# One block for the mixing and the expert phase, with expert 0's start beside the last two batches

## The chip, the cores and the metric

The kernel runs on one core of one Trainium2 chip. The metric is the device time of one execution in microseconds (us), as the median of several runs. The engines are named as in the profile: PE is TensorE's matmul stream and PEld its weight loads, DVE is VectorE, ACT is ScalarE, POOL is GpSimd, SP is SyncE, which here only issues DMAs. L1424 is line 1424 of the kernel.

## The reference, cut to what matters

The input x is 64 batches of 512 tokens of 512 numbers. All is fp32.

```python
x = x + tanh(g_xattn) * (rmsnorm(layernorm(x)) * g_res @ W_in + b_in + depool(rmsnorm(ctx)))   # "mixing"
logits = layernorm(x) @ router_w.T + router_b
top_vals, top_ids = top_k(logits, 2)                      # softmax over the two gives weights
for e in range(8):                                        # at most 1024 tokens per expert (CAPACITY)
    xin = layernorm(x)[tokens of e]                       # the first 1024 tokens that chose e
    a = xin @ W[e]; b = xin @ V[e]                        # 512 x 1024 each
    out[tokens of e] += (a * silu(b)) @ W_out[e] * w      # 1024 x 512
x = x + tanh(g_ffn) * out
```

Only the first 1024 tokens that choose an expert are served, so once every expert's list is full no further batch has to be routed.

## The kernel before, in words

The kernel has two phases, each a block of its own: `mix` and then `experts`. At the end of a block every engine comes to the same point before any goes on.

**Precision.** PE's fp32 products are made of three: a number is split into a high part (`_hi`, a copy to the rounded fp32r format by ACT) and a low part (`_lo`, the difference, by DVE or POOL), and each product is hi*hi + hi*lo + lo*hi. So each operand has to be split before PE can use it.

**Mixing** (`mix`, lines 109 to 1132) runs over 64 batches `b` of 4 tiles of 128 tokens. For a tile PE turns the normalised tokens (`turn_tile`, 4 transposes), ACT and DVE split them (`hi_tile`, `lo_tile`), PE multiplies by W_in (`project`, 12 matmuls), DVE adds the residual (`add_tile`), and SP stores each batch's `x1`, 1 MB. Batches 0 to 15 are also routed, and the tokens go into lists in memory (`tokens_dram`). A flag then says whether all lists are full. With the inputs at hand they are, and batches 16 to 63 run as `quiet_batch`, with no routing. From batch 17 the depooled context rows are not added by PE: ACT gates them (`gate_pool`), SP stores them (`store_gated`), POOL gathers a row for each token by indirect DMA (`gather_pool`), and DVE adds them (`add_gathered`) one batch later; only then can SP store the batch (`store_summed`).

**Experts** (`experts`, from line 1152) runs over 8 experts, written out for the first and the last and as a loop between. An expert has 8 *units* (a quarter of HIDDEN, for V and then for W: unit 2q is a V unit, 2q+1 a W unit), each one level of a fast matrix product: 7 products of 6 matmuls instead of 8, for which the weights need 4 sums (`sum_weights`, POOL), the tokens 4 sums (`sum_tokens`, DVE), and the results 5 (`combine`, DVE). Then comes *lowering*: 8 tiles of 24 matmuls with W_out, whose result DVE weighs and adds to gathered rows of x (`add_out`), and POOL scatters back.

The order within a unit on DVE (L1729 to L1752) is written by hand: `split_sums` of the next unit (L1610), `u2` (a sum for which ACT first copies product 1 out of PSUM, `copy_p1`), `split_first` of the next unit (L1618), `u4`, `split_last`, `c22` and so on; in a W unit each result is also multiplied by the gate. PE waits for `u4` before its fifth product, the 25th of 42 matmuls, and for `c22` before its last. POOL's `sum_weights` two units ahead waits until `split_sums` has read the sums' buffer.

**The border.** After the block of `mix` ends, SP loads the 8 token tiles of expert 0 (L1303), then the second quarter's weights, the lists (L1307) and the first part of W_out (`o_raw`, L1299); the first quarter's weights were loaded during the last batches. Tokens go in 4 *pairs* of tiles: PE turns a pair (`turn_pair`, 8 transposes), ACT and DVE split it and its sums (`split_tokens`, `sum_tokens`, `split_token_sums`), and POOL makes the low part of the sums (`lo_first_sums`). DVE then works out each list place's weight (L1711 to L1717) and copies the expert's (`this_w`, L1722) before it enters the loop of units. On ACT the order in a quarter is: split the next unit's sums, `copy_p1`, split the next unit's blocks, `split_out` (W_out's part, which waits for `o_raw`), four gates, the split for the unit after that, `copy_p1` of the W unit.

```python
    def split_out(e, chunk):
        eng.wait_ge(o_loaded, DMA * (HC * e + chunk + 1))
        ...
    for p in range(PAIRS):                       # tensor engine, before the loop of experts
        turn_pair(0, p)
    # raise_unit, tensor engine
    eng.wait_ge(combined, len(SUMS) * unit + SUMS["u4"])
    multiply(m, 4)
```

Of the kernel before, what the change touches and what calls it, by code (L numbers as in the profile page):

```python
# [17 lines left out]
F32 = mybir.dt.float32  # L18
# [72 lines left out]
class Shared:  # L91


    def __init__(self, nc, ctx):
        self.eye = ctx.enter_context(nc.sbuf_tensor("eye", [P, P], F32))

        self.weights = ctx.enter_context(nc.sbuf_tensor("weights", [P, KC * D], F32))
        self.first_loaded = ctx.enter_context(nc.semaphore("wv_loaded0"))
        self.x1_stored = [ctx.enter_context(nc.semaphore(f"x1_stored{i}")) for i in range(GROUP)]
# [9 lines left out]
def mix(nc, io, x1_dram, tokens_dram, shared):  # L109

    MARKS = 13
    with ExitStack() as ctx:
        def sb(name, shape, dt=F32):
            return ctx.enter_context(nc.sbuf_tensor(name, shape, dt))
# [4 lines left out]
        def sem(name):  # L119
            return ctx.enter_context(nc.semaphore(name))  # L120


        eye = shared.eye
        decay = sb("decay", [ROWS, PATCHES])
# [27 lines left out]
        x_in = [sb(f"x_in{i}", [P, TPB, D]) for i in range(GROUP)]  # L152
        c_in = [sb(f"c_in{i}", [PATCHES, D_CTX]) for i in range(GROUP)]
        p_in = [sb(f"p_in{i}", [PATCHES, SEQ], F16) for i in range(GROUP)]
        x1 = [sb(f"x1_{i}", [P, TPB, D]) for i in range(GROUP)]
# [10 lines left out]
        pool_hi = [sb(f"pool_hi{i}", [PATCHES, D], F32R) for i in range(2)]  # L166
        pool_lo = [sb(f"pool_lo{i}", [PATCHES, D], F32R) for i in range(2)]
        onehot = [sb(f"onehot{i}", [PATCHES, SEQ], F32R) for i in range(2)]
# [16 lines left out]
        rows = [sb(f"rows{i}", [P, TPB, ROW]) for i in range(GROUP)]  # L185
# [5 lines left out]
        r_xt = [sb(f"r_xt{i}", [P, D]) for i in range(2)]  # L191
# [22 lines left out]

        ps_t = [ps(f"ps_t{i}", [P, D]) for i in range(2)]
        ps_o = [ps(f"ps_o{i}", [P, D]) for i in range(2)]
        ps_d = ps("ps_d", [P, D])
        ps_r = ps("ps_r", [P, D])
        ps_s = ps("ps_s", [P, TPB * EXPERTS])
        ps_p = ps("ps_p", [P, (TPB + 1) * EXPERTS])  # L220
# [110 lines left out]
        def turns(eng, turn, quiet_batch, after, rest=None):  # L331
# [12 lines left out]
            def still_open():  # L344
# [3 lines left out]
                flagged(lambda: turn(LAST, True, True), lambda: turn(LAST, False, True))  # L348

# [5 lines left out]
            flagged(still_open, all_full)  # L355
            flag = eng.value_load(active[0:1, 0:1], min_val=0, max_val=1)
            with eng.If(flag > 0):
                for b in range(BATCH, BATCH + 3):
                    after(b, b % GROUP)
                if rest:  # L360
                    rest()
# [1446 lines left out]
```

## Time and profile before

| | |
|---|---|
| median of 3 runs | 2064.21 us (2063.07 to 2065.48) |
| the profiled execution: own time | 2064.81 us |
| its span, first to last instruction | 2063.0 us |
| PE busy | 1991.7 us, 97% |
| DVE busy | 1567.5 us, 76% |
| ACT busy | 954.0 us, 46% |
| POOL busy | 979.1 us, 47% |
| mean granted TensorE clock | 0.991 |

Mixing fills the first 1012 us of the span, the experts the rest. Times in rows count from the start of the span. A matmul row's own duration overlaps the next one's, so distances between starts tell more than durations.

### The profile page before, as it was taken

The page shows a single profiled execution, that of the slowest core. Times are in us where ns is not written, and L with a number is a line of the kernel's source. Part 1 is how long each engine was busy: PE and PEld are TensorE (multiplying, and loading weights), DVE is VectorE, ACT ScalarE, POOL GpSimd, SP SyncE. Part 2 cuts the span into 40 slices and gives each one's busy share as a digit, 9 for nine tenths or more (in the row PEclk, how much of TensorE's full clock was granted, in tenths as well). Part 3 has the DMA queues.
Part 4 walks back from the last instruction along what each step waited for, and adds up shares of the span by engine and source line. Part 5 has one row for each costly group of instructions (what it writes and reads, how often), then busy time and mean ns, then how long its engine had stood idle before and what let it go on. Part 6 is the DMA issues. An engine that isn't in the chain of part 4 may idle for free. (4 is left out here: it accounts for less than half of the span.)

```text
span 2063.0 us, 31312 instructions
## 1 busy us (share of the span) xinstructions
PE 1991.7 (97%) x9703; PEld 1633.7 (79%) x9703; DVE 1567.5 (76%) x3224; ACT 954.0 (46%) x1609; POOL 979.1 (47%) x903
## 2 busy tenths in 40 slices
PE   5999999999999999999779999999999999999998
PEld 3888888788888888888668878788888887888776
DVE  7788888788888888888678587776777767677673
ACT  3556565555555555555344334343443434343341
POOL 2145455555555555555364453545535345353532
PEclk9999999999999999999989999999999999999999
DMA  5456653688888888888632323223222332232311
GB/s 150 146 181 232 218 177 109 195 270 271 275 268 265 268 268 276 269 269 278 213 81 82 125 85 108 97 81 127 99 94 86 102 112 97 97 113 77 107 45 67
DMA packets 177200, 334.17 MB, mean 162 GB/s; under 512 B 26480, under 2 KB 61300, under 8 KB 177079
## 3 DMA queue, kind: packets, MB, share of 16 engines
q1 hardware_dynamic: 140428, 231.03, 34.8%
q0 software_dynamic: 33600, 99.92, 14.8%
q10 hardware_dynamic: 3051, 1.73, 0.3%
q8 instruction: 60, 0.98, 0.2%
q14 instruction: 61, 0.50, 0.1%
HBM read 224.20 MB, written 119.05 MB: 166 GB/s over the span
## 5 line engine op out<-in xcount | busy, mean ns | idle before, releaser
L593 PE MATMUL ps_o<-w_hi,xt_hi 128*128 128x512 f32 x1024 | 422.5, 413 | 0.0
L595 PE MATMUL ps_o<-w_hi,xt_lo 128*128 128x512 f32 x1024 | 402.9, 393 | 0.0
L594 PE MATMUL ps_o<-w_lo,xt_hi 128*128 128x512 f32 x1024 | 400.1, 391 | 0.0
L1424 PE MATMUL bank<-t_hi,a_hi 128*128 128x512 f32 x896 | 355.4, 397 | 23.9 <-DVE t_lo L1675 11.7
L1425 PE MATMUL bank<-t_lo,a_hi 128*128 128x512 f32 x896 | 350.4, 391 | 0.0
L1426 PE MATMUL bank<-t_hi,a_lo 128*128 128x512 f32 x896 | 350.2, 391 | 0.0
L731 ACT ACTIVATE xt_hi<-ps_t 128x512 fp32r<-128x512 f32 x256 | 151.9, 593 | 358.2 <-PE ps_t L567 358.2
L894 DVE SCALAR_TENSOR_TENSOR x<-ps_o,gate,x_in 128x512 f32<-128x512 f32 x256 | 191.8, 749 | 116.8 <-PE ps_o L595 87.7
L526 POOL DMA_INDIRECT rows<-pool_dram,plug_rows x188 | 205.0, 1090 | 56.2 <-issue 51.2
L1424 PEld LDWEIGHTS bank<-t_hi,a_hi 128*128 128x128 f32 x896 | 168.9, 188 | 76.4 <-DVE raised L1633 21.3
L595 PEld LDWEIGHTS ps_o<-w_hi,xt_lo 128*128 128x128 f32 x1024 | 192.1, 188 | 43.5
L593 PEld LDWEIGHTS ps_o<-w_hi,xt_hi 128*128 128x128 f32 x1024 | 192.7, 188 | 35.2
L594 PEld LDWEIGHTS ps_o<-w_lo,xt_hi 128*128 128x128 f32 x1024 | 193.5, 189 | 33.8
L1361 POOL DMA_INDIRECT out_x<-acc,this_ids x64 | 71.8, 1122 | 291.0 <-DVE acc L1695 291.0
L725 ACT ACTIVATE xn<-x_in,shift,scale 128x512 f32<-128x512 f32 x256 | 206.2, 806 | 2.4 <-DVE shift L867 2.4
L1424 PE MATMUL bank<-o_hi,h_hi 128*128 128x512 f32 x512 | 202.1, 395 | 2.8 <-ACT h_hi L1569 2.1
L1426 PE MATMUL bank<-o_hi,h_lo 128*128 128x512 f32 x512 | 199.8, 390 | 0.0
L1425 PE MATMUL bank<-o_lo,h_hi 128*128 128x512 f32 x512 | 199.2, 389 | 0.0
L1426 PEld LDWEIGHTS bank<-t_hi,a_lo 128*128 128x128 f32 x896 | 168.9, 189 | 35.9
L468 POOL TENSOR_TENSOR scale<-spread,half 128x5 f32<-128x5 f32 x64 | 78.1, 1220 | 249.9 <-DVE spread L862 249.9
L1425 PEld LDWEIGHTS bank<-t_lo,a_hi 128*128 128x128 f32 x896 | 169.1, 189 | 33.6
L887 DVE TENSOR_TENSOR xt_lo<-ps_t,xt_hi 128x512 fp32r<-128x512 f32 x256 | 174.9, 683 | 21.5 <-ACT xt_hi L731 18.3
(171 smaller groups left out, 3690.7 us busy)
## 6 DMA issues: line engine op xcount, KB each, us to landing
x_in<-in_x SPq DMA_DIRECT2D x64, 1024.0 KB
out_x<-x SPq DMA_DIRECT2D x63, 1024.0 KB, 5.2
c_in<-in_ctx SPq DMA_DIRECT2D x64, 308.0 KB
o_raw<-in_W_out SPq DMA_DIRECT2D x64, 256.0 KB, 3.0
tok<-tokens_dram SPq DMA_DIRECT2D x56, 256.0 KB, 2.8
weights<-in_W SPq DMA_DIRECT2D x16, 512.0 KB, 3.5
weights<-in_V SPq DMA_DIRECT2D x16, 512.0 KB, 4.6
wv_raw<-in_W SPq DMA_DIRECT2D x16, 512.0 KB, 3.6
```

What stands on the lines that cost most here:

```text
L468: eng.tensor_tensor(scale[k % 2][:], spread[k % 2][:], half[:], ALU.pow).then_inc(scale_ready, 1)
L526: eng.indirect_dma_start(rows[k][:, t, 0:D], None, pool_dram[k], bass.IndirectOffsetOnAxis(plug_rows[:, t % 2, column:column + 1], 0), bou ...
L593: eng.matmul(ps_o[j][:], xt_hi[j][:, own], w_hi[:, c, :], start=c == 0, stop=False)
L594: eng.matmul(ps_o[j][:], xt_hi[j][:, own], w_lo[:, c, :], start=False, stop=False)
L595: mm = eng.matmul(ps_o[j][:], xt_lo[j][:, own], w_hi[:, c, :], start=False, stop=last and c == KC - 1)
L725: eng.activation(xn[t % 2][:], x_in[k][:, t, :], ACT.Identity, bias=shift[k % 2][:, t:t + 1], scale=scale[k % 2][:, t:t + 1]).then_inc(nor ...
L731: eng.activation(xt_hi[j][:], ps_t[j][:], ACT.Copy).then_inc(hi_ready, 1)
L887: eng.tensor_tensor(xt_lo[j][:], ps_t[j][:], xt_hi[j][:].bitcast(F32), ALU.subtract).then_inc(lo_ready, 1)
L894: eng.scalar_tensor_tensor(x1[k][:, t, :], ps_o[t % 2][:], gate[:], x_in[k][:, t, :], ALU.mult, ALU.add).then_inc(x1_ready, 1)
L1424: eng.matmul(out, s_hi, m_hi, start=first, stop=False, skip_group_check=True)
L1425: eng.matmul(out, s_hi, m_lo, start=False, stop=False, skip_group_check=True)
L1426: return eng.matmul(out, s_lo, m_hi, start=False, stop=last, skip_group_check=True)
```

## The change

Both phases become functions that return one part for each engine, and one block runs, on each engine, the part of `mix` and then the part of `experts`, with no common point between. Buffers are placed anew on two sides of SBUF, so that those of expert 0's start lie where buffers of `mix` are no longer used in the last two batches. A semaphore `room` counts what is free. New semaphores: `lists_done` (POOL, when all list entries are written), `room` (SP), `over` (DVE, when all of batch 63's sums are done). The start of expert 0 (`prologue`) is placed within batches 62 and 63 on every engine. The pairs use the tiles `tok` and `acc[0:2]` in turn, and four PSUM banks that routing no longer needs. The expert parts of PE, ACT and SP wait for `over`.

In the units DVE's split of the next unit's sums comes after `u2`, and both splits of blocks after `u4`. The list weights are worked out, and `this_w` is copied, after the units and before lowering. ACT's `split_out` in expert 0 also waits for the last stores.

The diff, cut to its core, with changes of indentation left out:

```diff
 # sync, mix
+            def first_room(b):
+                eng.wait_ge(shared.lists_done, 1)
+                eng.wait_ge(patch_ready, BATCH)
+                eng.wait_ge(x1_ready, TPB * b)
+                eng.wait_ge(summed, TPB * (b - 1 - FIRST_GATHERED))
+                hold(eng, x1_stored[0], DMA * (BATCH // GROUP), shared.room)
+            def second_room(b):
+                eng.wait_ge(summed, TPB * (b - 1 - FIRST_GATHERED))
+                hold(eng, x1_stored[1], DMA * (BATCH // GROUP), shared.room)
             def gathered_batch(b, k):
+                if b == BATCH - 2:
+                    first_room(b)
+                    prologue.load_first_pair(eng, 0)
+                if b == BATCH - 1:
+                    prologue.load_first_pair(eng, 1)
+                    prologue.load_first_pair(eng, 2)
+                    second_room(b)
                 if b + 1 < BATCH:
                     store_gated(b + 1)
                 if b >= FIRST_GATHERED:
                     store_summed(b - 1, (k - 1) % GROUP)
+                if b == BATCH - 1:
+                    prologue.load_first_pair(eng, 3)
                 eng.wait_ge(x1_ready, TPB * (b + 1))
...
 # gpsimd, mix: quiet_batch
+                if b == BATCH - 2:
+                    eng.wait_ge(shared.room, 1)
+                    prologue.sum_weights(eng, 0)
+                if b == BATCH - 1:
+                    prologue.low_sums(eng)
 # tensor, mix: quiet_batch, after a tile's project
+                    if b == BATCH - 2 and t == TPB - 1:
+                        eng.wait_ge(r_copied, TPB * (GROUP * ROUTED - 2) - 1)
+                        eng.wait_ge(logits_ready, GROUP * ROUTED - 3)
+                        eng.wait_ge(taken_ready, GROUP * ROUTED - 3)
+                        prologue.turn_pair(eng, 0, 0)
+                    if b == BATCH - 1 and t > 0:
+                        if t == 1:
+                            eng.wait_ge(gated_ready, BATCH - FIRST_GATHERED)
+                        prologue.turn_pair(eng, 0, t)
 # scalar, mix: quiet_batch, after a tile's own work
+                    if end:
+                        if t == 0:
+                            prologue.hi_tokens(eng, 0, 0)
+                        if t == 1:
+                            prologue.hi_token_sums(eng, 0, 0)
+                        if t == 2:
+                            prologue.hi_tokens(eng, 0, 1)
+                            eng.wait_ge(shared.room, 2)
+                            prologue.hi_weights(eng, 0)
+                        if t == 3:
+                            prologue.hi_token_sums(eng, 0, 1)
+                            for p in (2, 3):
+                                prologue.hi_tokens(eng, 0, p)
+                                prologue.hi_token_sums(eng, 0, p)
 # vector, mix: quiet_batch
                         if b > FIRST_GATHERED:
                             add_gathered(b - 1, (k - 1) % GROUP, t)
                     if end:
+                        if t == 0:
+                            prologue.lo_tokens(eng, 0, 0)
+                        if t == 2:
+                            prologue.lo_tokens(eng, 0, 1)
+                        if t == 3:
+                            prologue.lo_weights(eng, 0)
+                            for p in (2, 3):
+                                prologue.lo_tokens(eng, 0, p)
+                if end:
                         for t in range(TPB):
                             add_gathered(b, k, t)
+                    hold(eng, summed, TPB * (BATCH - FIRST_GATHERED), shared.over)
 # experts: helpers that the prologue calls (the rest of them as before)
+        def load_first_pair(eng, p):
+            if p >= 2:
+                eng.wait_ge(turned, p - 1)
+            for tile, t in zip(pair_tiles(0, p), (p, p + PAIRS)):
+                eng.dma_start(tile[:], tok_rows[0][:, t, 0:D]).then_inc(first_tok_loaded[p % 2], DMA)
+        def low_sums(eng):
+            for p in range(PAIRS):
+                lo_first_sums(eng, p)
+            sum_weights(eng, 1, 1, 0, W_UNIT)
+        def lo_first_tokens(eng, e, p):        # prologue.lo_tokens
+            lo_tokens(eng, e, p)               # the two low parts
+            sum_tokens(eng, e, p)              # the four sums
 # sync, experts (tensor and scalar wait for over likewise)
-                for p in range(PAIRS):
-                    for t in (p, p + PAIRS):
-                        eng.dma_start(h[:, t, 0:D], tok_rows[0][:, t, 0:D]).then_inc(first_tok_loaded[p], DMA)
+            eng.wait_ge(shared.over, 1)
                 load_quarter(eng, io, wv_raw[1], 0, 1, wv_loaded[1])
                 eng.dma_start(list_expert[:], io["c_list_expert"]).then_inc(const_loaded, DMA)
                 for e in range(EXPERTS):
                     eng.dma_start(lists[:, e].rearrange("p (t w) -> p t w", w=META), meta[e]).then_inc(const_loaded, DMA)
 # vector, experts: body
-                    if later(e):
-                        hold(eng, new_ready, ET * e, passed)
-                    eng.tensor_copy(this_w[:], own_w[:, bass.ds(e * ET, ET)]).then_inc(weights_ready, 1)
                     for q in range(QUARTERS):
                         for m in range(2):
...
-                            if not ends:
-                                split_sums(unit + 1, 1 - m)
...
                             combine(unit, m, "u2", u2, 1, p1, "p6", None)
                             if not ends:
-                                split_first(unit + 1, next_q, 1 - m)
+                            lo_weight_sums(eng, unit + 1, 1 - m)
                             combine(unit, m, "u4", into["c22"], 2, u2, "p5", "u2")
                             if not ends:
-                                split_last(unit + 1, next_q, 1 - m)
+                            lo_weight_first(eng, unit + 1, next_q, 1 - m)
+                            lo_weight_last(eng, unit + 1, next_q, 1 - m)
                             combine(unit, m, "c22", into["c22"], 3, into["c22"], "p7", "u4")
...
+                if later(e):
+                    hold(eng, new_ready, ET * e, passed)
+                else:
+                    weigh_lists()
+                eng.tensor_copy(this_w[:], own_w[:, bass.ds(e * ET, ET)]).then_inc(weights_ready, 1)
                     eng.wait_ge(weights_ready, e + 1)
 # scalar, experts: split_out
+                    if not later(e):
+                        for i in range(2, GROUP):
+                            eng.wait_ge(shared.x1_stored[i], DMA * (BATCH // GROUP + (i == GROUP - 1)))
                     eng.activation(o_hi[:, chunk, :], o_raw[:], ACT.Copy).then_inc(o_hi_ready, 1)
```

`weigh_lists` holds what stood at L1707 to L1717, the wait for the lists included; the three clears of `acc` stay at the head of DVE's expert part, behind a wait for all four pairs to be turned. `split_sums`, `split_blocks`, `split_first`, `split_last`, `split_tokens` and `split_token_sums` are renamed `hi_weight_sums`/`lo_weight_sums`, `hi_weight_blocks`, `lo_weight_first`, `lo_weight_last`, `hi_tokens`/`lo_tokens` and `hi_token_sums`.

## Rows read from the trace of the kernel before

**Rows 1.** The page's part 1: busy time, share of the span, instructions.

```profile
PE 1991.7 (97%) x9703; PEld 1633.7 (79%) x9703; DVE 1567.5 (76%) x3224; ACT 954.0 (46%) x1609; POOL 979.1 (47%) x903
```

**Rows 2.** PE's timeline at the border: start, duration, idle before with its releaser.

```profile
1022.81 1.97 PE L1418 MATMUL bank<-eye,h 128*128 128x128 f32 x8 [10.73 <-DMA h<-tokens_dram]
...
1040.50 0.77 PE L1424 MATMUL bank<-t_hi,a_hi 128*128 128x512 f32 x1 [11.71 <-DVE t_lo L1675]
...
1050.35 0.50 PE L1424 MATMUL bank<-t_hi,a_hi 128*128 128x512 f32 x1 [2.44 <-DVE h L1633]
```

**Rows 3.** Windows of expert 0's first 20 us: length; PE, PEld, DVE, ACT, POOL busy; clock; DMA.

```profile
1040.50:1050.35 9.85, 7.41 (x25) 5.45 (x25) 8.83 (x14) 4.18 (x7) 7.16 (x8) 0.82 0.00 0
1050.35:1062.00 11.65, 11.44 (x42) 8.97 (x42) 5.53 (x9) 5.27 (x9) 7.90 (x10) 0.85 0.57 181
```

**Rows 4.** The timeline of SP's queue at the border: start, duration of issues.

```profile
1001.18 12.73 SPq L428 DMA_DIRECT2D out_x<-x  x2
...
1017.32 4.91 SPq L1303 DMA_DIRECT2D h<-tokens_dram  x8
1022.27 0.65 SPq L106 DMA_DIRECT2D wv_raw<-in_W  x1
...
1024.74 9.34 SPq L1307 DMA_DIRECT2D lists<-tokens_dram  x8
```

**Rows 5.** DMA issues from 960 to 1045 us: KB each, median us to landing.

```profile
out_x<-x SPq DMA_DIRECT2D x5, 1024.0 KB, 4.8
...
o_raw<-in_W_out SPq DMA_DIRECT2D x1, 256.0 KB, 2.9
```

**Rows 6.** The lists' tile: ns of an issue (least, median, most), first and last start.

```profile
L1307 SPq DMA_DIRECT2D lists<-tokens_dram x8: 656/670/2710, 1024.7 to 1033.4; - x8
```

**Rows 7.** ACT's timeline at the border and in expert 0's first unit.

```profile
1024.82 0.38 ACT L1548 ACTIVATE h<-bank 128x256 f32<-128x256 f32 x1 [2.66 <-PE bank L1418]
...
1048.83 1.28 ACT L1529 ACT_TABLE_LOAD   x1
```

**Rows 8.** DVE's timeline at the border.

```profile
1012.78 3.09 DVE L1091 TENSOR_TENSOR x<-x,rows 128x512 f32<-128x512 f32 x5
...
1028.26 0.41 DVE L1675 TENSOR_TENSOR t_lo<-bank,t_hi 128x256 fp32r<-128x256 f32 x1
...
1041.90 1.83 DVE L1711 TENSOR_TENSOR is_own<-lists,list_expert 128x64 f32<-128x64 f32 x2
...
1046.01 0.17 DVE L1722 COPY this_w<-own_w 128x8 f32<-128x8 f32 x1
```

**Rows 9.** PE's timeline in expert 3: the 25th matmuls of V, W and V.

```profile
1431.43 0.48 PE L1424 MATMUL bank<-t_hi,a_hi 128*128 128x512 f32 x1
...
1441.56 0.50 PE L1424 MATMUL bank<-t_hi,a_hi 128*128 128x512 f32 x1 [0.33 <-DVE raised L1633]
...
1451.22 0.50 PE L1424 MATMUL bank<-t_hi,a_hi 128*128 128x512 f32 x1
```

**Rows 10.** The timeline of ACT and DVE in the same W unit.

```profile
1438.04 0.58 ACT L1516 ACTIVATE work<-bank 128x512 f32<-128x512 f32 x1
1438.17 1.23 DVE L1610 TENSOR_TENSOR a_lo<-a_sum,a_hi 128x1024 fp32r<-128x1024 f32 x1 [1.65 <-ACT a_hi L1499]
...
1439.31 0.68 DVE L1633 TENSOR_TENSOR work<-bank,work 128x512 f32<-128x512 f32 x1
...
1440.83 0.68 DVE L1633 TENSOR_TENSOR raised<-bank,work 128x512 f32<-128x512 f32 x1
```

**Rows 11.** The timeline at expert 0's first lowering tile.

```profile
1126.44 0.47 PE L1424 MATMUL bank<-o_hi,h_hi 128*128 128x512 f32 x1 [0.26 <-ACT h_hi L1569]
...
1127.98 0.95 DVE L1688 TENSOR_TENSOR h_lo<-h,h_hi 128x768 fp32r<-128x768 f32 x1
```

**Rows 12.** DVE's splits of sums and first blocks: ns (least, median, most).

```profile
L1610 DVE TENSOR_TENSOR a_lo<-a_sum,a_hi x64: 1215/1226/1285, 1021.4 to 1993.4; 128x1024 fp32r<-128x1024 f32 x64
...
L1618 DVE TENSOR_TENSOR a_lo<-wv_raw,a_hi x32: 680/918/1820, 1060.5 to 1995.4; 128x512 fp32r<-128x512 f32 x32
```

More of the change, by code:

```diff
@@ L329, in judged, with turns @@
             return not isinstance(g, int) or g >= ROUTED - 1
-        def turns(eng, turn, quiet_batch, after, rest=None):
+        def turns(eng, turn, quiet_batch, after, closing):
             for g in range(ROUTED):
@@ new lines, in sync @@
+                with eng.Fori(ROUTED, LAST) as g:
+                    turn(g)
+                load_first_quarter()
+                turn(LAST, last=True)
+                eng.wait_ge(shared.lists_done, 1)
+                eng.wait_ge(shared.over, 3)
+                hold(eng, x1_stored[0], DMA * (BATCH // GROUP), shared.room)
+                hold(eng, x1_stored[1], DMA * (BATCH // GROUP), shared.room)
+                for p in range(ET // 2):
+                    prologue.load_first_pair(eng, p)
@@ L807, in quiet_batch @@
                     nk = (k + 1) % GROUP
-                    end = b == BATCH - 1
+                    end = last and k == GROUP - 1
                     for t in range(TPB):
@@ new lines, in after, with closing @@
+            def after():
+                for b in range(BATCH, BATCH + 3):
+                    for t in range(TPB):
+                        route_step(b // GROUP, b, b % GROUP, t)
+            def closing():
+                hold(eng, hi_ready, TPB * BATCH, shared.over)
+                eng.wait_ge(shared.room, 2)
+                prologue.hi_weights(eng, 0)
+                for p in range(ET // 2):
+                    prologue.hi_tokens(eng, 0, p)
+                    prologue.hi_token_sums(eng, 0, p)
@@ L1132, in _ @@
-                turns(eng, turn, quiet_batch, after, free_slots)
+                        if not (last and k >= GROUP - 2):
+                            stats(b + 2, g + 1 + (k + 2) // GROUP, ak, (t,))
+                        if t == 0 and not end and not (isinstance(b, int) and b == 0):
+                            shifts(b + 1, nk)
+                        if t == 0 and not end:
+                            patches(b + 1, nk)
+                            onehots(b + 1, g + 1 + (k + 1) // GROUP, nk)
@@ L1135, with closing @@
+            def closing():
+                hold(eng, x1_ready, TPB * BATCH, shared.over)
+                eng.wait_ge(shared.room, 2)
+                prologue.lo_weights(eng, 0)
+                for p in range(ET // 2):
+                    prologue.lo_tokens(eng, 0, p)
+            turns(eng, turn, quiet_batch, after, closing)
+        return sync, gpsimd, tensor, scalar, vector
 S1, S2, S3, S4, A11, A12, A22 = range(7)
```

2179 lines of the change are left out of this document (1110 added, 1069 removed).

## The prediction

> **What bounds the kernel now.** I read the busy times first: PE is busy 97% of the span and nothing else is above 76% [rows 1]. So time can only be won where PE stands still or runs at the lower clock. I then followed PE's timeline in order of time, and it shows three kinds of place. The largest is the border: 10.73 us without PE work before pair 0 is turned at 1022.81, so mixing ends at 1012.1, and 11.71 us before the first product at 1040.50 [rows 2]. From the last mixing matmul to the first product are 28.4 us. The second is expert 0's first unit, which waits 2.44 us for `u4` [rows 2], because DVE was with the list weights from 1041.90 to 1046.2 [rows 8]. The granted clock is 0.82 and 0.85 in the two windows that hold these 20 us [rows 3]; of two levels, 1.2 and 2.4 GHz, that is 36% and 30% of the time at the lower one, which costs half of it, 1.8 us in each. The third is small but comes 32 times: from a V unit's 25th matmul to a W unit's are 10.13 us, from W to V 9.66 [rows 9]. The W unit loses 0.47 us waiting for `u4`.
>
> **The change part by part.** The sum is made in the time of the profiled execution, 2064.81 us, 0.6 above the median of 2064.21.
>
> *Part 1, the border.* The loads, turns and splits of three pairs go beside batches 62 and 63, the fourth pair does not. I follow it in order.
>
> PE gets three pairs to turn before its last `project`. Eight transposes took 1.97 us at the border at a partly low clock [rows 2], so 1.0 each, 3.0 in all. Pair 1 can be loaded only when batch 62 is complete, when SP issues batch 61's 1 MB store at 1001.18 [rows 4], some 10.5 us before PE's last tile would have ended. With that store in front, which takes 4.8 [rows 5], and 2 us more for its own bytes at the far end, it lands 3.5 to 5.7 before that end. PE wants it about two tiles, 6.0, before. It waits 0.3 to 2.5; I take 1.2. Last mixing matmul: 1012.1 + 4.2 = 1016.3.
>
> Pair 3 stands in SP's queue behind `store_summed(62)`, which needs `add_gathered(62, 3)`, and that follows the last `add_tile`. These two DVE steps, with some lag from pair 1's 2.6 us of splits ahead of them, take 1.7: 1018.0. The store's and pair 3's three issues take 1.6 (0.61 each for the loads of rows 4, 0.4 for the store): 1019.6. From the second load's issue, 1018.5, to the first turn were 4.3 with a megabyte of stores just ahead [rows 2, 4], and the same stands here: 1023.9. From there PE's turn to ACT's first copy takes 2.0 [rows 2, 7], from that copy to the last low part 3.85 (1024.82 to 1028.67) [rows 7, 8]: 1029.8. Only then does DVE come to batch 63's four `add_gathered`, 0.62 each [rows 8], and to `over`, for which PE waits: 1032.3. So the first product comes **8.2 us earlier**. Bounds: 1029 (pair 3 lands 2.9 after its issue, as `o_raw` did [rows 5]) and 1035.5 (pair 1 at its far end, and POOL beside DVE's four sums).
>
> *Part 2, what is late next: `o_raw`.* SP's expert part also waits for `over`, so what it issued under cover now starts with the first product: two loads of weights and one of constants, eight lists, and only then `o_raw`. From the first weight load to the first list took 2.5, the lists 9.34 [rows 4]. A list's issue is 0.67 in the median, though, and the long ones (up to 2.71) stood behind 2 MB of tokens [rows 6], which are no longer there; 1 MB of x1 and 1 MB of weights are. Bounds: 1.5 + 8 x 0.67 + 2.9 = 9.8 us to landing, and 2.5 + 9.4 + 2.9 = 14.8; I take 12.7, since half of the backlog remains. On ACT `split_out` stands in front of four gates, the next sums' split and the W unit's `copy_p1`. Behind the landing come its 0.6, the table's load of 1.28 [rows 7], four gates of 0.53, 1.0 and 0.5, then DVE's `u2` (0.6) and split of sums (1.14), and 0.73 from the start of `u4` to PE [rows 9, 10]: 8.0. So PE can start the 25th matmul of unit 1 at 20.7 after the first product. It gets there at 16.8: 66 matmuls of 0.228 are 15.0, the low clock costs 1.5, and unit 0's `u4` about 0.3 now that the list weights have gone. It waits **3.9 us** (1.0 to 6.0). Before, this matmul came at 1062.0, 21.5 after the first product; now at 1032.3 + 20.7 = 1053.0, 9.0 earlier. I charge 1.75 for a spell of low clock behind the wait, as behind the 2.44 one [rows 3]. Border and first two units: **-7.3 us**.
>
> *Part 3, the list weights* move in front of expert 0's lowering. They hold DVE for 4.3 (1041.90 to 1046.18) [rows 8]. Behind them waits the split of tile 1 of lowering, which started at 1127.98 [rows 11]; 0.5 later by part 4, it starts at 1132.8 and is done at 1133.7. PE wants it 24 matmuls after its first one: 1126.9 + 5.5 = 1132.4. **+1.3 us** (0 to 3, with a spell of low clock). The stall of unit 0 thus goes in part to here. Copying `this_w` later for the other seven costs nothing: it stood under PE's first 12 matmuls of the expert, which DVE's `u2` waits for.
>
> *Part 4, the order in the units.* In a W unit `u2` now starts when `copy_p1` ends, 1438.65, and not behind the split of sums, 1439.31; the split takes 1.14 from start to start, so `u4` starts at 1438.65 + 0.6 + 1.14 = 1440.4, 0.43 before 1440.83 [rows 10]. That is nearly all of the 0.47. In a V unit `u2` waits for the 12th matmul, 3.0 us into the unit, so `u4` follows at 4.75, and PE can go on at 5.48, when it wants to (24 x 0.228 = 5.47): neither won nor lost, and up to 0.1 each if DVE comes late. What is behind `u4` comes later, since both block splits now stand before `c22`: from `u4` to `c22` 0.6 + 0.92 + 0.33 in place of 0.93, less the 0.43: 0.49 later. In three W units of an expert this is hidden by PE's last products. In the fourth it reaches the split of the first tile of h, for which PE already waits, 0.26 [rows 11]; lowering starts 0.49 later instead of 0.43 earlier. Per expert 3 x (-0.43) + 3 x 0.1 + 0.49 = -0.5: **-4.0 us** in all. Bounds: -15 (0.47 won in all 32 W units) and +4 (only the late lowering is left).
>
> Moved under cover at no cost: `sum_weights` of unit 0 on POOL, ACT's splits, and DVE's for pair 0. The cover is that batches 62 and 63 have no statistics for batches to come; without it DVE would delay `lo_tile`, and PE with it. The later wait of `split_out` for the stores ends about 5 us behind `over`, before `o_raw`.
>
> Sum: 2064.8 - 7.3 + 1.3 - 4.0 = 2054.8, at the median's level 2054.2. I predict **2054 us**.
>
> A rule speaks against part 4. The Trainium skill (GPSIMD Engine Reference, Specifications) says that POOL shares its SBUF interfaces with VectorE and contends with DVE instructions that have two SBUF inputs. DVE's split of sums has two, and it now stands between `u2` and `u4`, for which PE waits. The trace shows such a stretch for the split of first blocks, 0.68 alone and up to 1.82, but none for the split of sums: 1.215 to 1.285 in all 64 [rows 12]. By the rows its 1.14 stands; by the rule it would be rival C.
>
> **The rivals.**
>
> *A, the border stays as long.* Pair 3's load behind the store, and DVE's order behind pair 3, keep `over` at 1035 to 1036, and `o_raw` lands at the far end, 14.8. Then the 25th matmul of unit 1 comes at 1035.5 + 22.8 = 1058.3, 3.7 earlier, less 1.75; with +1.3 and half of part 4 the change wins 1 to 3 us: 2062. For it speaks that everything of pair 3 is in one chain with nothing beside it; against it, that three pairs really are out of the way.
>
> *B, the order pays in full.* If lowering does not start later, since its DVE steps are stretched less, and all W units win 0.43, part 4 gives -13.8 and the time is 2044 to 2045. The wait of 0.26 at the start of lowering [rows 11] speaks against it: DVE is already last there.
>
> *C, slower: the split of sums gets longer.* POOL works beside it, and it takes 1.14 x 0.918/0.68 = 1.54 from start to start, the stretch of the first blocks' median [rows 12]. Each V unit then loses 0.4, 12.8 in all, W units win nothing, and lowering starts 0.9 later in each expert, 7.2 in all: with -7.3 and +1.3 the time is 2078. It decides from a stretch of 0.2 on, where parts 1 to 4 cancel. Against it: POOL's sums wait for this split to end, so POOL has little to do beside it.
>
> **How the numbers follow.** The forecast has 0.56, A 0.14, B 0.20, C 0.10. The bounds of part 1 (3.3 either way), part 2 (2.9 and 2.1) and part 4 taken together give the forecast 2047 to 2061. The range for all is 2043 to 2062; it leaves out C and the farther half of A and B. 0.2% is 4.1 us, about what a measurement can tell: under 2060.1 is faster. The forecast is faster but for 0.02, B is faster, A is the same but for 0.03 on the faster side, C slower but for 0.02: faster 0.78, same 0.14, slower 0.08.
>
> **What would show it.** Right: pair 0 to 2 turned between mixing matmuls, a wait of about 1 before pair 1, pair 3 some 8 us after the last `project`; first product near 1032; one wait of 3 to 4 us in unit 1 with ACT's `split_out` released by `o_raw`; V to W near 9.7; the wait at the start of lowering longer by about 0.9. Wrong: no idle in unit 1 (`o_raw` early), the split of sums above 1.3, or DVE's work in batch 63 delaying `lo_tile` so that PE idles there.

## The result and the profile after

| | before | after |
|---|---|---|
| time, median | 2064.61 us (2063.07 to 2065.48, 4 runs) | 2081.23 us (2080.65 to 2081.74, 4 runs) |
| ratio | | 1.0082, 95% interval 1.0069 to 1.0095 |
| span of the profiled execution | 2063.0 us | 2079.7 us |

The change made the kernel 16.6 us slower; 2054 was forecast, 10 us faster. Beside the experiments below the kernel before was timed again: 2064.46 and 2064.40 us, and 2065.53 in the one run beside `e8_sign`.

The page's first part of after stands beside [rows 1]:

```profile
PE 2010.0 (97%) x9703; PEld 1634.8 (79%) x9703; DVE 1591.3 (77%) x3224; ACT 951.8 (46%) x1609; POOL 979.0 (47%) x903
```

PE is busy 97% of the span in both kernels, with the same 9703 matmuls, for 18.3 us longer, and its idle time is 69.7 us against 71.3. So PE takes longer for the same work. The idle time says less: some waits have gone and others have come, as follows.

PE's timeline at the border answers to [rows 2] (start, duration; in brackets the idle time before and what ended it; `DVEq L60` is DVE's release `over`):

```profile
1000.65 1.03 PE L1439 MATMUL bank<-eye,tok 128*128 128x128 f32 x8
...
1010.50 1.06 PE L1439 MATMUL bank<-eye,acc 128*128 128x128 f32 x8 [2.44 <-DMA acc<-tokens_dram]
...
1014.59 1.03 PE L1439 MATMUL bank<-eye,tok 128*128 128x128 f32 x8
...
1026.28 1.97 PE L1439 MATMUL bank<-eye,acc 128*128 128x128 f32 x8 [7.90 <-DMA acc<-tokens_dram]
...
1036.45 0.80 PE L1665 MATMUL bank<-t_hi,a_hi 128*128 128x512 f32 x1 [8.20 <-DVEq L60]
...
1058.46 0.80 PE L1665 MATMUL bank<-t_hi,a_hi 128*128 128x512 f32 x1 [5.01 <-DVE raised L1814]
```

Three pairs are turned between mixing matmuls, as the change means. The first product comes at 1036.45 instead of 1040.50, 4.05 us earlier. The 25th matmul of unit 1 comes at 1058.46 instead of 1062.07, with a wait of 5.01 in front of it and matmuls of 0.80 behind it. Expert 0's lowering starts at 1126.21 instead of 1126.44 [rows 11]: nearly all of the 3.6 us in front is lost, about 2.3 in the 4.54 us at a granted clock of 0.50 behind that wait (1058.46 to 1063.00), and 1.31 in a longer wait at the start of lowering (1.57 where [rows 11] have 0.26).

The rest happens in every expert. PE's timeline in expert 3, the 25th matmuls of V, W, V, W, then the first matmuls of lowering tiles 0 and 2, beside [rows 9]:

```profile
1437.61 0.46 PE L1665 MATMUL bank<-t_hi,a_hi 128*128 128x512 f32 x1
...
1447.43 0.51 PE L1665 MATMUL bank<-t_hi,a_hi 128*128 128x512 f32 x1
...
1457.72 0.50 PE L1665 MATMUL bank<-t_hi,a_hi 128*128 128x512 f32 x1 [0.38 <-DVE h L1814]
...
1467.69 0.50 PE L1665 MATMUL bank<-t_hi,a_hi 128*128 128x512 f32 x1
...
1513.69 0.47 PE L1665 MATMUL bank<-o_hi,h_hi 128*128 128x512 f32 x1 [1.62 <-ACT h_hi L1776]
...
1525.76 0.48 PE L1665 MATMUL bank<-o_hi,h_hi 128*128 128x512 f32 x1
```

From V to W are 9.82 us (10.13 before): the W units' wait has gone, as forecast. But a V unit waits 0.38 now, lowering waits 1.62 to start (0.31 before), and two lowering tiles last 12.07 us (11.78 before) without any wait in them. In the kernel before, one expert's period (first product to first product, mean over experts 1 to 7) is 126.48 us; now it is 129.13. Expert 1 starts 0.88 late, and 0.88 + 6 x 2.65 = 16.8 is the loss of the whole span (16.7). The case is settled within an expert.

Where the 12.07 come from, eight consecutive starts in the lowering of expert 3 show. After:

```profile
1517.74 0.39 PE L1667 MATMUL bank<-o_hi,h_lo 128*128 128x512 f32 x1
1517.97 0.40 PE L1665 MATMUL bank<-o_hi,h_hi 128*128 128x512 f32 x1
...
1519.37 0.40 PE L1665 MATMUL bank<-o_hi,h_hi 128*128 128x512 f32 x1
1519.61 0.39 PE L1666 MATMUL bank<-o_lo,h_hi 128*128 128x512 f32 x1
```

Before, the same stretch of lowering:

```profile
1509.80 0.39 PE L1425 MATMUL bank<-o_lo,h_hi 128*128 128x512 f32 x1
1510.03 0.39 PE L1426 MATMUL bank<-o_hi,h_lo 128*128 128x512 f32 x1
...
1511.39 0.39 PE L1426 MATMUL bank<-o_hi,h_lo 128*128 128x512 f32 x1
1511.62 0.39 PE L1424 MATMUL bank<-o_hi,h_hi 128*128 128x512 f32 x1
```

Eight steps (a step is the distance from one matmul's start to the next one's) take 1.87 us after and 1.82 before, 0.2338 and 0.2275 each, at a granted clock of 1.00 in both. No line names a cause: no wait, no idle time, and the durations (0.39 to 0.40) hardly differ. Over all lowering matmuls the step is 0.2274 before and 0.2334 after; in W units 0.2277 and 0.2331; in V units 0.2274 and 0.2283. So it belongs to some operands and not to others, and what differs between them is where they lie. No row of the profile shows an address; these are of the kernels' allocations. The offset is that of the stationary operand (128x128) over the moving one (128x512), counted from a multiple of 512 bytes: before, 0 in all three; after, V units (`a0`, V's split weights, over `t`, the split tokens) 0, W units (`a1` over `t`) 224, lowering (`h` over `o`, the split W_out) 64.

### The profile page after: what moved, and what is told of

It is laid out like the page before. It is cut to its first block and busy times, and to the rows that moved or that the text cites. A ratio compares the mean times of both kernels' runs of the same rounds, so it can differ in the third digit from the quotient of the medians.

```text
span 2079.7 us, 31337 instructions
## 1 busy us (share of the span) xinstructions
PE 2010.0 (97%) x9703; PEld 1634.8 (79%) x9703; DVE 1591.3 (77%) x3224; ACT 951.8 (46%) x1609; POOL 979.0 (47%) x903
## 5 line engine op out<-in xcount | busy, mean ns | idle before, releaser
L1665 PE MATMUL bank<-t_hi,a_hi 128*128 128x512 f32 x896 | 359.7, 401 | 16.0 <-DVEq L60 8.2
L1665 PEld LDWEIGHTS bank<-t_hi,a_hi 128*128 128x128 f32 x896 | 169.1, 189 | 71.3 <-DVE raised L1814 14.5
```

What stands on the lines that cost most here:

```text
L1665: eng.matmul(out, s_hi, m_hi, start=first, stop=False, skip_group_check=True)
```

## The experiments

Three theories stood at the start: A, a matmul's step depends on how its two operands lie to each other in SBUF; B, it is slowed by the other engines or by the side of SBUF on which a tile lies; C, the order in the units makes W units and lowering late.

### Operands set to one offset, and to other offsets

`e1_aligned`, the changed kernel with:

```diff
+        this_ids = sb("this_ids", [P, ET], I32)
+        this_w = sb("this_w", [P, ET])
         o_hi = sb("o_hi", [P, HC, D], F32R)
...
-        this_ids = sb("this_ids", [P, ET], I32)
-        this_w = sb("this_w", [P, ET])
...
+        sb("pad_a", [P, 72])
         a_hi.append(sb("a_hi1", [P, 7, QC, P], F32R))
```

> The changed kernel with 288 bytes of pad ahead of a_hi1 and the two small tiles this_ids and this_w set ahead of o_hi, so that the tiles that one product reads together (t with a0, t with a1, h with o) start a multiple of 512 bytes apart, as they all did in the kernel before. Theory A (a matmul starts 0.0058 us later where its two operands in SBUF are not so aligned; 360 matmuls of an expert's W units and lowering, 8 experts): starts 0.2275 us apart in all units again, one expert's period from 129.1 back to 126.5 us, and 2064 us (2061 to 2067), 17 under the changed kernel's 2081. Rival B (the matmuls are slowed by what the other engines and queues do at that time, or by which side of SBUF a tile lies on): nothing moves, 2081 (2080 to 2082.5). Rival C (the order of the unit sums makes W units and lowering late): the same 2081, with the waits at the 25th matmuls as in the changed kernel.

`e1a_mod128`, the changed kernel with `sb("pad_o", [P, 24])` ahead of `o_hi` and `sb("pad_h", [P, 16])` ahead of `h`.

> The changed kernel with pads of 96 and 64 bytes ahead of o_hi and h: t and a1, and h and o, start a multiple of 128 but not of 512 bytes apart (128 more than one). Theory A with a step of 128 bytes or less: 2064 us (2061 to 2067) as in the aligned kernel. Theory A with a step of 256 or 512 bytes: 2081 as in the changed kernel. Between the two if an offset of 128 costs less than one of 32 or 64. Rivals B and C: 2081.

`e3_shifted`, the kernel before with:

```diff
-        this_ids = sb("this_ids", [P, ET], I32)
-        this_w = sb("this_w", [P, ET])
         h = sb("h", [P, HC, CAPACITY])
...
         h_lo = [sb(f"h_lo{i}", [P, HC, P], F32R) for i in range(2)]
+        this_ids = sb("this_ids", [P, ET], I32)
+        this_w = sb("this_w", [P, ET])
...
+            if m == 1:
+                sb("pad_a", [P, 8])
+            a_hi.append(sb(f"a_hi{m}", [P, 7, QC, P], F32R))
+            a_lo.append(sb(f"a_lo{m}", [P, 7, QC, P], F32R))
```

> The kernel before with nothing but two tiles moved: 32 bytes of pad ahead of a_hi1 and a_lo1, and h 64 bytes lower, so that the offsets between operands are those of the changed kernel (t to a1: 32 over a multiple of 512; h to o: 64) without the rest of the change. Theory A: starts 0.2333 us apart in W units and lowering, 0.2275 in V units, an expert's period about 128.6 and 2081 us (2077 to 2084). Rivals B and C: no change, 2064.6 (2063.5 to 2066).

The edit doesn't repeat the changed kernel's offsets, as that text has it: its W units stand at 32, where after has 224, and its `h` lies 64 below `o` (448), where after has it 64 above.

`e4_offsets`, the kernel before with only `this_ids` moved behind `h_lo`, and 64 bytes of pad ahead of `a_hi1`, 192 more ahead of `a_hi0`.

> The kernel before with other offsets from a multiple of 512 bytes: t to a0 (V units) 256, t to a1 (W units) 64, h to o (lowering) 32. Theory A: W units and lowering at 0.2333 us from start to start; V units tell whether 256 bytes count as aligned (0.2275) or not (0.2333). Time 2081 if V units are fast, about 2089 if they are slow too. If the slowing belongs to the offset of 32 alone or of 64 alone, one of W units and lowering stays at 0.2275. Rivals B and C: 2064.6, 0.2275 everywhere.

`e8_sign`, run last, the kernel before with `own_w`, `this_ids` and `this_w` moved behind `h_lo`, 128 bytes of pad ahead of `t_hi` and 128 ahead of `a_hi1`.

> The kernel before with other offsets between operands, counted from a multiple of 512 bytes: stationary over moving 0 in V units, 128 above in W units, and in the lowering h 64 above o, where the run with shifted tiles had it 64 below. Theory A with the sign (64 above costs in full, 64 below a quarter): lowering starts 0.2333 us apart as in the changed kernel, W units 0.2325 as in the run with 96 and 64 bytes of pad, V units 0.2275; period 127.7 us, time 2074. Rival (the sign plays no part, and the changed kernel's lowering was slow for something else in it): lowering at 0.2290 as with h 64 below, period 127.0, 2069.

Measured: `e1_aligned` 2072.38 us (ratio to before 1.0038, 1.0024 to 1.0053), `e1a_mod128` 2080.76 (1.0073, 1.0056 to 1.0090), `e3_shifted` 2069.29 (1.0023, 1.0014 to 1.0033); one run each of `e4_offsets` 2075.66 and `e8_sign` 2078.33. The steps, each the mean of 700 to 1478 gaps between consecutive starts in PE's timeline (gaps with a wait left out), and the period:

| run | V: offset, step us | W: offset, step us | lowering: offset, step us | period us |
|---|---|---|---|---|
| before | 0, 0.2274 | 0, 0.2277 | 0, 0.2274 | 126.48 |
| after | 0, 0.2283 | 224, 0.2331 | 64, 0.2334 | 129.13 |
| e1_aligned | 0, 0.2283 | 0, 0.2278 | 0, 0.2273 | 127.86 |
| e1a_mod128 | 0, 0.2282 | 384, 0.2329 | 128, 0.2325 | 128.89 |
| e3_shifted | 0, 0.2271 | 32, 0.2333 | 448, 0.2290 | 127.03 |
| e4_offsets | 256, 0.2273 | 64, 0.2333 | 480, 0.2333 | 127.75 |
| e8_sign | 0, 0.2273 | 128, 0.2326 | 64, 0.2333 | 127.82 |

The starts of lowering tiles 0 and 2 of expert 3 in `e1_aligned` and in `e3_shifted`:

```profile
1509.28 0.47 PE L1666 MATMUL bank<-o_hi,h_hi 128*128 128x512 f32 x1 [1.67 <-ACT h_hi L1777]
...
1521.07 0.48 PE L1666 MATMUL bank<-o_hi,h_hi 128*128 128x512 f32 x1
```

```profile
1509.58 0.47 PE L1428 MATMUL bank<-o_hi,h_hi 128*128 128x512 f32 x1 [0.22 <-ACT h_hi L1573]
...
1521.45 0.48 PE L1428 MATMUL bank<-o_hi,h_hi 128*128 128x512 f32 x1
```

11.79 and 11.87 us, against 12.07 in after. The step follows the offset in both kernels: moving tiles by 32 or 64 bytes brings the slow step into the kernel before, and setting the offsets back takes it out of the changed one, with every tile on the side where it was. That speaks for A and leaves B no place. The 0.2283 of V units at offset 0 are not B either: in expert 3 the excess is a step of 0.30 to 0.34 right behind the 25th matmul, the one that needs `u4`, and with the old order of the splits (`e2_old_order`, below) and the same offsets a V unit's step is 0.2270. Nor is it one tile's address by itself. In `e8_sign` V and W units read the same `t`, and one is fast and the other slow; and by the allocations W's weights there lie where `e4_offsets`, with `t` 128 bytes lower, has V's: slow (0.2326) in the one, fast (0.2273) in the other.

The details of A were partly wrong. The offsets 0 and 256 are fast; 32, 64, 224 and 480 cost 0.006 us a matmul; 128 and 384 nearly that; and 448, which is 64 below, costs a quarter, where 64 above costs all (`e8_sign` was run for this sign). A step that counts modulo 128, which `e1a_mod128` tried, is out.

The size of A was wrong as well: `e1_aligned` won 8.9 us, not 17, and `e3_shifted` and `e4_offsets` lost 4.8 and 11.2, not 17. (`e8_sign` has the period forecast, 127.8; its time, 4 over the forecast, is of a single run.) By the period, slow steps in W units and lowering cost 1.27 us an expert either way, taken out of the changed kernel (129.13 to 127.86) or put into the kernel before (126.48 to 127.75, `e4_offsets`). Two reasons can be read. A longer step in W units costs little: in `e3_shifted` 168 W matmuls x 0.0056 are 0.94 us an expert, but from V0's first to W3's last matmul are 78.82 us against 78.50 before (mean of experts 1 to 6), 0.32 more, because the W unit's 25th matmul waits for DVE anyway and waits less. What counts is lowering, 192 x 0.006 = 1.15 us an expert. And the period of `e1_aligned` is still 127.86, 1.4 over the kernel before, and its row above shows where: lowering waits 1.67 to start. That is theory C's place.

### The order of the splits

`e2_old_order`, the changed kernel with:

```diff
+                        if not ends:
+                            lo_weight_sums(eng, unit + 1, 1 - m)
...
                         combine(unit, m, "u2", u2, 1, p1, "p6", None)
                         if not ends:
-                            lo_weight_sums(eng, unit + 1, 1 - m)
+                            lo_weight_first(eng, unit + 1, next_q, 1 - m)
                         combine(unit, m, "u4", into["c22"], 2, u2, "p5", "u2")
                         if not ends:
-                            lo_weight_first(eng, unit + 1, next_q, 1 - m)
                             lo_weight_last(eng, unit + 1, next_q, 1 - m)
```

> The changed kernel with the splits of the next unit's weights put back between the additions of u2 and u4 as in the kernel before; its operands stay where the change put them. Theory A, second part (beside the operands' offsets, the new order delays VectorE's last additions of h at an expert's end and so the start of its lowering by 1.3 us, 8 times): one expert's period from 129.1 to 127.8 us, and 2071 us (2069 to 2074). Rival (the order is free, and the 1.3 us come from what else was moved, the list weights or the memory): 2081 (2080 to 2082.5). Rival (the new order pays and would be missed): 2084 or more.

`e5_aligned_old_order` has this edit and that of `e1_aligned`.

> The aligned kernel with the old order of the splits as well, so that of the change only the moved loads, turns and splits of the first expert are left. Theory A: the two losses add up, a period of 126.5 us as in the kernel before, and 2062 us (2060 to 2064), two or three under the kernel before for the border's shorter path. Rival (the order is free): 2072 as the aligned kernel. Rival (something else of the change costs in every expert): a period over 127.0 and 2066 or more.

Measured: `e2_old_order` 2072.80 us (1.0045, 1.0029 to 1.0060), 8.4 under after; period 127.54. `e5_aligned_old_order` 2063.09 (0.9995, 0.9986 to 1.0005); period 126.17, under that of before. 8.9 and 8.4 make 17.3, and both edits together win 18.1: the two losses add up, and with them the whole of the 16.6 is accounted for. The two or three microseconds that the expectation had under the kernel before lie within the noise: the interval holds 1.

What the order costs stands on DVE's timeline at the end of expert 3. After, from `u4` to the last sum of h:

```profile
1505.99 0.68 DVE L1814 TENSOR_TENSOR raised<-bank,work 128x512 f32<-128x512 f32 x1
1506.22 0.74 POOL L1410 TENSOR_TENSOR a_sum<-weights 128x256 f32<-128x256 f32 x1 [4.97 <-DVE a_lo L1482]
1506.59 0.91 DVE L1490 TENSOR_TENSOR a_lo<-weights,a_hi 128x512 fp32r<-128x512 f32 x1
1506.91 1.19 POOL L1411 TENSOR_TENSOR a_sum<-weights 128x256 f32<-128x256 f32 x1
1507.43 0.96 DVE L1498 TENSOR_TENSOR a_lo<-weights,a_hi 128x256 fp32r<-128x256 f32 x1
1508.07 0.91 POOL L1413 TENSOR_TENSOR a_sum<-a_sum,weights 128x256 f32<-128x256 f32 x1
1508.31 0.68 DVE L1814 TENSOR_TENSOR raised<-bank,raised 128x512 f32<-128x512 f32 x1
...
1512.05 0.68 DVE L1827 TENSOR_TENSOR h<-bank,h 128x512 f32<-128x512 f32 x1
1512.15 1.46 ACT L1776 ACTIVATE h_hi<-h 128x256 fp32r<-128x256 f32 x3 [5.95 <-DVE h L1827]
```

`e5_aligned_old_order`, the same stretch:

```profile
1498.27 0.68 DVE L1815 TENSOR_TENSOR raised<-bank,work 128x512 f32<-128x512 f32 x1
1498.88 0.41 DVE L1499 TENSOR_TENSOR a_lo<-weights,a_hi 128x256 fp32r<-128x256 f32 x1
1498.91 0.97 POOL L1414 TENSOR_TENSOR a_sum<-a_sum,weights 128x256 f32<-128x256 f32 x1
1499.21 0.68 DVE L1815 TENSOR_TENSOR raised<-bank,raised 128x512 f32<-128x512 f32 x1
...
1502.92 0.68 DVE L1828 TENSOR_TENSOR h<-bank,h 128x512 f32<-128x512 f32 x1
1503.03 1.46 ACT L1777 ACTIVATE h_hi<-h 128x256 fp32r<-128x256 f32 x3 [4.81 <-DVE h L1828]
```

From `u4` to `c22` are 2.32 us after and 0.94 here, 1.38 more. Of these 0.84 are the first block split itself, which now stands behind `u4` (1506.59 to 1507.43), as forecast, and 0.55 are a stretch of the second, 0.88 from start to start against 0.33. Counted from the unit's first matmul (1501.13 after, 1493.15 here), `u4` comes 0.26 earlier (4.86 against 5.12) and `c22`, with what follows, 1.12 later (7.18 against 6.06). The reader is to see POOL: its sums start when the split of sums ends (the releaser in its row), and in the new order that is just when both block splits run. They take 0.91 and 0.96 us; the second takes 0.41 when it runs later, and over 32 of each kind the medians are 0.955 and 0.411. That is the stretch by POOL of which rival C spoke, on other instructions: the split of sums itself takes 1.214 to 1.220 us in all 64 after, unstretched.

### The border

`e6_pair3`, on top of `e5_aligned_old_order`, on SP's queue:

```diff
+                if b == BATCH - 1:
+                    prologue.load_first_pair(eng, 3)
                 if b >= FIRST_GATHERED:
                     store_summed(b - 1, (k - 1) % GROUP)
-                if b == BATCH - 1:
-                    prologue.load_first_pair(eng, 3)
```

> The aligned kernel with the old order, and on SyncE's queue the load of the first expert's last pair of token tiles ahead of the store of batch 62 instead of behind it. Theory A (border: that load starts 7.5 us late because the store ahead of it waits for VectorE's sums): load at 1012.5 instead of 1020.0, turned at 1020 instead of 1025.9, first product at about 1033 instead of 1036.1, and 2.5 to 3 us less than the aligned kernel with the old order, 2059 (2057.5 to 2061). Rival (VectorE's queue sets the border, not the load): first product and time move by under 1 us, 2061.5.

`e7_border`, that and on DVE:

```diff
                         if t == 3:
-                            prologue.lo_weights(eng, 0)
-                            for p in (2, 3):
-                                prologue.lo_tokens(eng, 0, p)
+                            prologue.lo_tokens(eng, 0, 2)
                 if end:
                     for t in range(TPB):
                         add_gathered(b, k, t)
                     hold(eng, summed, TPB * (BATCH - FIRST_GATHERED), shared.over)
+                    prologue.lo_weights(eng, 0)
+                    prologue.lo_tokens(eng, 0, 3)
```

> As the run with the early load, and on VectorE the four sums of batch 63 and the release of the second part behind the splits of pair 2 and ahead of the splits of the first weights and of pair 3. Theory A: VectorE releases the second part at about 1025.5 instead of 1036, so that the first product starts at 1029 to 1031, and o_raw is asked for 10 us earlier, so that the wait of 4.2 us at the first unit's 25th matmul goes: 9 us under the aligned kernel with the old order, 2053 (2050 to 2057). Rival (the splits of pair 3 and the weights, now last, and GpSimd's sums behind them hold the first unit instead): first product early, but idle inside the first unit, 2057 to 2060.

Measured: `e6_pair3` 2062.07 us (0.9989, 0.9980 to 0.9998), not to be told from its base, and its first product at 1036.67 as before it. Its timeline of PE:

```profile
1019.69 1.06 PE L1440 MATMUL bank<-eye,acc 128*128 128x128 f32 x8 [0.42 <-DVE raised L1516]
...
1036.67 0.79 PE L1666 MATMUL bank<-t_hi,a_hi 128*128 128x512 f32 x1 [15.91 <-DVEq L60]
```

Its timeline of DVE, at pair 3's split:

```profile
1029.41 0.69 DVE L1524 TENSOR_TENSOR t_lo<-bank,t_hi 128x512 fp32r<-128x512 f32 x1 [1.88 <-ACT t_hi L1472]
```

Pair 3 is turned 6.7 us earlier, and PE only waits longer for the same release. So theory A of that expectation is wrong and its rival right: the order of work on DVE, not the load behind the store, set the border. DVE still waits for pair 3 here, 1.88 us (2.54 in `e5_aligned_old_order`), because ACT makes its high part behind that of pair 2's sums, for which DVE has to be done first: ACT starts it at 1028.53 here and at 1028.38 there.

`e7_border` takes 2054.83 us (0.9955, 0.9941 to 0.9969), 8.3 under `e5_aligned_old_order` and 9.6 under the kernel before. PE's timeline:

```profile
1031.39 0.77 PE L1666 MATMUL bank<-t_hi,a_hi 128*128 128x512 f32 x1 [11.21 <-DVE t_lo L1528]
...
1036.48 0.77 PE L1666 MATMUL bank<-t_hi,a_hi 128*128 128x512 f32 x1 [2.19 <-POOL t_lo L1421]
...
1043.72 0.50 PE L1666 MATMUL bank<-t_hi,a_hi 128*128 128x512 f32 x1 [0.93 <-DVE h L1815]
...
1053.81 0.50 PE L1666 MATMUL bank<-t_hi,a_hi 128*128 128x512 f32 x1 [0.29 <-DVE raised L1815]
```

The first product comes 5.2 us earlier than in `e5_aligned_old_order` (1036.55), now released by pair 3's split, and it waits inside unit 0 for POOL's sums, 2.19, as the rival said. But the wait at unit 1's 25th matmul falls from 5.29 to 0.29, because `o_raw` is asked for at 1037.15 and not at 1047. The windows around that matmul (length; PE busy and its instructions; granted clock; DMA share; GB/s), `e5_aligned_old_order`:

```profile
1055.00:1059.12 4.12, 0.00 (x0) 0.86 0.56 154
1059.12:1064.00 4.88, 4.88 (x12) 0.50 0.08 31
```

`e7_border`:

```profile
1043.72:1053.81 10.09, 9.80 (x43) 1.00 0.66 209
1053.81:1058.00 4.19, 4.19 (x18) 1.00 0.00 0
```

Behind the wait of 5.29 us the clock stands at its lower level, 0.50, for at least 4.9 us, which costs half of that; without the wait it stays at 1.00. Expert 1 then starts at 1164.56 instead of 1172.48, 7.9 earlier: 5.3 from the earlier 25th matmul and 2.6 from what is behind it, where the clock stays up. DVE's new order was only run with the early load; over `e6_pair3`, which has that load, it wins 7.2 us.

## Why the prediction was wrong

| term | predicted us | measured us |
|---|---|---|
| first product earlier (part 1) | -8.2 | -4.05 |
| wait of unit 1 for `o_raw` (part 2) | +3.9 | +5.01 |
| low clock behind that wait | +1.75 | about +2.3 |
| list weights (part 3) | +1.3 | 0.0 |
| border and first two units together | -7.3 | -0.4 (`e5_aligned_old_order`) |
| order in the units (part 4) | -4.0 | +8.4 |
| operands at other offsets | no term | +8.9 |

**The steps that failed** are three. The sum has no term for where the change puts its tiles (+8.9), part 4 has the wrong sign (+8.4 for -4.0), and the border with the first two units returns next to nothing (-0.4 for -7.3: expert 1's first product is at 1172.48 in `e5_aligned_old_order`, 1172.84 before). They make 28, less 1.3 for the list weights, against the 26.6 from -10.0 to +16.6. The first two turned a gain into a loss, each nearly as large as the whole gain forecast, and `e1_aligned` and `e2_old_order` show each by itself. The rows of the kernel before could not price the first: all its operands lie at offset 0, and one step of 0.2275 us stands in every unit. But it was the one part of the diff that touched all 360 W and lowering matmuls of an expert, and it was not even bounded.

**Part 4.** The steps were in the right place. W units lost their wait (V to W 9.82, "near 9.7"), and lowering did start later. The text had `u4` to `c22` at 0.6 + 0.92 + 0.33 = 1.85; they took 2.32, as POOL's sums stretch the second split from 0.41 to 0.96. `u4` came 0.26 earlier in a W unit, not 0.43. Lowering starts 1.14 later behind the last W unit's first matmul (12.56 us against 11.42), not 0.49, and PE's wait for it is 1.31 longer (1.62 - 0.31), where the text had about 0.9. A V unit waits 0.38 where the text had "neither won nor lost": in the second quarter's, DVE is still at the late sums of the W unit before, so that `u2` starts 3.52 us into the unit and not at 3.0. So an expert of `e1_aligned` takes as long from V0 to W3 as before (78.53 us, 78.50 before), and only the late lowering is left, the far bound of the text (+4) and more.

The rule of the Trainium skill (GPSIMD Engine Reference, Specifications) on POOL and DVE instructions with two SBUF inputs was weighed for the split of sums alone. The trace agrees with it: 0.41 to 0.96 us for a split with POOL beside it. It held for the two splits that the new order moved under POOL's sums.

**Rival C** came out with its sign and nearly its time (2078), by another road: its own mechanism, the stretched split of sums, did not happen (1.22 us throughout), and 8.9 us of the loss are the operands'. That its time is near is luck.

**Part 1.** Pair 1 made PE wait 2.44 us, as the far bound said (2.5), so that the last mixing matmul ends at 1018.4, not 1016.3. Pair 3 was asked for at 1020.38 (1018.0 to 1019.6 in the text) and turned at 1026.28. Then DVE's four sums of batch 63 took 4.63 us, not 2.5: three took 0.68 each and the last 2.83, with POOL's low part of pair 3's sums beside it, as there was one beside the split of 2.83:

```profile
1019.82 3.42 POOL L1420 TENSOR_TENSOR t_lo<-raised,t_hi 128x1024 fp32r<-128x1024 f32 x1 [6.88 <-ACT t_hi L1477]
...
1032.96 2.83 POOL L1420 TENSOR_TENSOR t_lo<-raised,t_hi 128x1024 fp32r<-128x1024 f32 x1 [2.81 <-ACT t_hi L1477]
```

```profile
1020.96 2.83 DVE L1490 TENSOR_TENSOR a_lo<-weights,a_hi 128x512 fp32r<-128x512 f32 x1
...
1031.71 4.63 DVE L1184 TENSOR_TENSOR x<-x,rows 128x512 f32<-128x512 f32 x4
```

`e6_pair3` shows that the late load, on which the text's chain rests, was not what held the border: with the load out of the way, the splits ahead of these sums, one of them stretched to 2.83, and ACT's high parts between them end no earlier.

**Part 2** was right in kind: `o_raw` lands late, ACT's `split_out` waits for it, and PE waits behind both:

```profile
1047.24 0.66 SPq L1586 DMA_DIRECT2D o_raw<-in_W_out  x1
```

```profile
1050.42 0.63 ACT L1763 ACTIVATE o_hi<-o_raw 128x512 fp32r<-128x512 f32 x1 [8.84 <-DMA o_raw<-in_W_out]
1051.07 1.28 ACT L1753 ACT_TABLE_LOAD   x1
...
1055.37 0.58 ACT L1740 ACTIVATE work<-bank 128x512 f32<-128x512 f32 x1
```

It lands some 14 us behind the first product, near the far end of the text (14.8). With the wait, the clock behind it and the smaller gain in front, the border returns nothing: without the two losses, `e5_aligned_old_order` is level with the kernel before.

**Part 3** cost nothing: in `e5_aligned_old_order` from the start of expert 0's lowering to expert 1's first product are 46.35 us (1126.13 to 1172.48), in the kernel before 46.40. After, the five steps of the list weights take 0.23 to 0.29 us each with POOL idle, not the 0.7 to 1.1 that they took beside POOL's sums at the border, so that DVE is done in 1.3 us, the copy of `this_w` included, instead of 4.3. The copy's later place, which the text had at no cost, seems to win a little in the other experts: in expert 3 the first unit's split of sums starts 0.94 us into the unit in `e5_aligned_old_order` and 1.39, behind the copy, in the kernel before, and the first V to W takes 9.94 against 10.14 (means of experts 1 to 6). That is most of the 0.3 us by which the period of `e5_aligned_old_order` is shorter; no run moves the copy alone.

## What to carry to other kernels

When a change moves tiles, compare the addresses of the operands that a matmul reads together, before and after; a longer step shows in no wait and no busy share, only in the distance from start to start. An instruction that is moved away from one wait moves beside something else: look up what runs on POOL there before its old duration is used. And behind a moved border, find the queue that releases the next part: the load that looked late was worth nothing by itself, and the order on DVE on top of it was worth 7 us.

## What the runs showed of the hardware

With fp32r operands of 128x128 and 128x512, a matmul starts 0.2274 us behind the one ahead when the stationary operand's SBUF address lies 0 or 256 bytes over a multiple of 512 from the moving one's, and 0.2325 to 0.2334 at 32, 64, 128, 224, 384 and 480; 448 takes 0.2290. That is 2.6% of the kernel's main operation at most, with the granted clock at 1.00 throughout. Why an offset of 64 below costs a quarter of one above, the runs don't tell; other offsets were not tried, nor other shapes.

DVE instructions with two SBUF inputs took up to four times as long beside POOL's: 0.68 to 2.83 us for one split, 0.41 to 0.96 for another, 0.23 to 0.29 and 0.7 to 1.1 for the list weights. In the four stretched rows shown (splits of 0.91, 0.96 and 2.83, the last sum of 2.83) the DVE instruction ends 0.3 to 0.55 us behind the POOL instruction that was running when it started, so the price looks like what is left of POOL's instruction and not like a factor; no run was made for it.
